# A graph layer on one core: the gathered node part P kept as f32 rows and split into three bf16 parts in the main loop

## The chip, the cores and the metric

The kernel runs on one core of a Trainium2 chip. The time is that of one execution on the device, in microseconds (us). The engines are TensorE (PE in the profile; PEld is its weight load), VectorE (DVE), ScalarE (ACT), GpSimd (POOL) and SyncE (SP). An engine name with a q behind it (SPq, ACTq) is that engine's sequencer while it issues a DMA. The 16 DMA engines are shared by the queues q0 (filled by POOL), q1 (by SP) and q10 (by ACT).

## What is computed

There are 6250 nodes with 128 features and 100000 edges, sorted by their target `dst`.

```
h    = relu(layernorm(x))
feat = concat(h[dst], h[src] - h[dst])
m    = relu(feat @ W1 + b1) @ W2 + b2
out  = x + (segment_max(m, dst), and 0 for a node without an edge)
```

With W1 = [Wa; Wb] the first product is h[dst] @ (Wa - Wb) + h[src] @ Wb. The kernel computes P = h @ (Wa - Wb) and Q = h @ Wb once for each node; an edge then needs P[dst] + Q[src].

## The kernel before

**Stages.** The nodes are read, normalised and turned (from the span's start to about 65 us); Q is computed and stored in the DRAM table `q_table`. Then comes the P stage: 13 batches b of 4 x 125 nodes (the last of 2 x 125), PE line 588. Then the main loop over 196 groups g of 512 edges.

**P stage.** The main loop has to bring P[dst] to the edges by a TensorE product with a one-hot matrix in bf16, and keeps f32 accuracy by splitting P into three bf16 parts (high, middle, low), whose sum is P. Before, the split is made once for each node in the P stage: ScalarE rounds the PSUM result to bf16 (L503), VectorE takes the rest (L753), ScalarE rounds the rest (L505), VectorE takes what is left (L756). SP then stores all three parts in `p_planes` (L250, L251: 336 KB and 39 KB for each batch), and issues a load of a row buffer `rowbuf` for the main loop behind it (L236, 256 KB each, eight in all). `p_part` has three slots (PS = 3), so batch b waits until the stores of batch b-3 have landed. After batch 2 ScalarE issues a copy of x to `out` (3125 KB, L436).

**Main loop.** For each group:
- POOL gathers the Q rows of the sources into the ring `G`, four indirect DMAs of 128 rows for each group (L307). `G` has 20 slots (RING); the first nine are filled ahead of it by another path. POOL may fill the slot of group g only when `gi_done` says that PE has added group g-20.
- SP loads the row buffer (L236), the 42 rows of P from the group's first target on (`p_win`, 126 rows of 128 bf16 numbers, L261) and 42 rows of x (L264), eight groups ahead (AHEAD).
- VectorE makes the one-hot matrix (`onehot`, L768), two groups ahead.
- PE: `broadcast_p` (L606) multiplies `p_win` with the one-hot matrix, `add_q` (L615) adds the gathered rows, `messages` (L621) multiplies with W2, `turn` (L627) transposes, `select` (L635) picks each node's last edge.
- ScalarE: `hidden` (L519, relu), `evacuate` (L525), `store_window` (L532), which first waits for the landing of the store before it.
- VectorE: `select_columns` (L774), `scan` (L785, running maximum), `one_hot` (L768), `finish` (L792 and L796).

The order on each engine is the order in which the code is written; every wait is a semaphore written by hand. POOL does nothing else than gather in the main loop.

```
broadcast_p(0)
for s in range(NG + 1):      # PE
    add_q(s); turn(s - 1); broadcast_p(s + 1); messages(s); select(s - 1)
```

Of the kernel before, what the change touches and what calls it, by code (L numbers as in the profile page):

```python
# [6 lines left out]
def gnn_kernel(nc, x, src, dst, w1, b1, w2, b2, out):  # L7
# [39 lines left out]
    AHEAD = 8  # L47
    QS = 3
# [8 lines left out]
    p_planes = nc.dram_tensor("p_planes", (N, 3, F), bf16, kind="Internal").ap()  # L57
# [7 lines left out]
    with ctx:  # L65
# [3 lines left out]
        def sem(name):  # L69
# [7 lines left out]
        iota_win = sb("iota_win", [P, 1], f32)  # L77
        iota_free_i = sb("iota_free_i", [P, WN], i32)
# [16 lines left out]
        p_part = sb("p_part", [NP, PS, BT, 3, F], bf16)  # L95
        p_rest = sb("p_rest", [NP, 2, BT, F], f32)
# [24 lines left out]
        p_win = sb("p_win", [KW, AHEAD, F], bf16)  # L121
# [25 lines left out]
            p_done p_hi p_sub p_mid p_lo  # L147
# [4 lines left out]
            slow_v slow_store slow_idx slow_gather slow_scatter slow_zero slow_table slow_rows slow_raw raw_ready  # L152
# [31 lines left out]
        def p_planes_stored(eng):  # L184
            for c in range(PS):
                eng.wait_ge(p_stored[c], 32 * uses(PS, c, NB))
# [22 lines left out]
        def _(sp):  # L209
# [32 lines left out]
            plane_nodes = p_planes.rearrange("(p t) a f -> p (t a f)", t=NT)  # L242
            for b in range(NB):
                n, c = tiles_of(b), b % PS
                sp.wait_ge(S_["p_hi"], b + 1)
                sp.wait_ge(S_["p_mid"], b + 1)
                sp.wait_ge(S_["p_lo"], b + 1)
                cols = slice(b * BT * 3 * F, (b * BT + n) * 3 * F)
                rows = p_part[:, c, 0:n, :, :].rearrange("p t a f -> p (t a f)")
                sp.dma_start(plane_nodes[0:NA, cols], rows[0:NA]).then_inc(p_stored[c], 16)  # L250
                sp.dma_start(plane_nodes[NA:NP, cols], rows[NA:NP]).then_inc(p_stored[c], 16)  # L251
# [14 lines left out]
            p_planes_stored(sp)  # L266
# [13 lines left out]
        def _(pool):  # L280
# [31 lines left out]
            def slow_setup():  # L312
# [7 lines left out]
                for table in (wide_out, p_table[0:N, :]):  # L320
                    pool.dma_start(table.rearrange("(p a) f -> p a f", p=NT),
                                   zeros[0:NT, :].rearrange("p (a f) -> p a f", a=1).to_broadcast([NT, NP, F])
                                   ).then_inc(S_["slow_zero"], 16)
                pool.dma_start(p_table[N:N + P, :], zeros[:, :]).then_inc(S_["slow_zero"], 16)
                pool.wait_ge(S_["slow_zero"], 48)
                p_planes_stored(pool)
                for a in range(3):
                    pool.dma_start(p_table[0:N, :].rearrange("(p t) f -> p t f", t=NT), p_planes[:, a, :].rearrange("(p t) f -> p t f", t=NT), accum_op=ALU.add, max_dma_last_dim=4000
                                   ).then_inc(S_["slow_table"], 16)
                    pool.wait_ge(S_["slow_table"], 16 * (a + 1))  # L330
# [65 lines left out]
            with pool.If(any_wide > 0):  # L396
# [9 lines left out]
                pool.wait_ge(S_["slow_zero"], 64)  # L406
# [7 lines left out]
        def _(act):  # L414
# [84 lines left out]
            for b in range(NB):  # L499
                n, c, k = tiles_of(b), b % PS, b % 2  # L500
                act.wait_ge(S_["p_done"], b + 1)
                wait(act, p_stored[c], 32 * (b // PS))
                act.activation(p_part[:, c, 0:n, 0, :], p_ps[k][0:NP, 0:n * F].rearrange("p (t f) -> p t f", f=F), ACT.Copy).then_inc(S_["p_hi"], 1)  # L503
                act.wait_ge(S_["p_sub"], b + 1)
# [325 lines left out]
```

## Time and profile before

| | us |
|---|---|
| median of 3 runs | 1015.35 (1013.79 to 1016.13) |
| the profiled execution | 1014.29 |
| its span in the trace | 1012.5 |
| busy: PE / POOL / DVE / ACT | 836.8 / 743.3 / 522.7 / 294.3 |
| mean time of one gather on POOL (L307, 748 of them) | 0.949 |

The profile shows one execution. Busy shares are means over stages with different limits, so each stage has to be read by itself: the timeline and the windows below do that. In a timeline row the brackets give the idle time before the instruction and what ended it; "issue" means that the engine waited for nothing that the profile shows.

### The profile page before, as it was taken

Reading aid. Unit: us, or ns where it says so; the run is one execution under the profiler, and the core shown is the slowest. Engines: PE = TensorE matmul, PEld = TensorE weight load, DVE = VectorE, ACT = ScalarE, POOL = GpSimd, SP = SyncE. Lnnn points to the kernel's source line nnn. Section 1 sums busy time; section 2 is a strip of 40 time slices with the busy share of each in tenths; the row PEclk is TensorE's granted clock in tenths of the full one; section 3 lists DMA queues with packets and bytes.
Section 4 is the critical chain, followed back from the end, with each engine's and each line's share of the span. In section 5 each row is a group of like instructions: output and inputs, shape, how many; then the busy total and the mean of one; then the engine's idle time right before and its main releaser. Section 6 shows DMA issues by size and latency. Waiting matters only on the chain.

```text
span 1012.5 us, 18154 instructions
## 1 busy us (share of the span) xinstructions
PE 836.8 (83%) x4872; PEld 559.4 (55%) x4872; DVE 522.7 (52%) x1291; ACT 294.3 (29%) x533; POOL 743.3 (73%) x791
## 2 busy tenths in 40 slices
PE   4673599999999999999878878878888888788785
PEld 3562366666666666666555545555555555455553
DVE  5872356556556556556544444444444544444443
ACT  4872322322322322332222222222222222222221
POOL 5767577777777777777777777777777777777773
PEclk9995699999999999999999999999998999999999
DMA  9539555555555555555544444444544444444431
GB/s 217 168 110 301 151 154 142 135 138 140 138 136 141 136 134 140 140 136 138 128 120 120 123 121 123 122 120 115 130 120 112 124 125 121 120 122 121 120 81 32
DMA packets 109176, 134.52 MB, mean 133 GB/s; under 512 B 50265, under 2 KB 67491, under 8 KB 108885
## 3 DMA queue, kind: packets, MB, share of 16 engines
q1 hardware_dynamic: 71642, 73.96, 27.5%
q0 software_dynamic: 25024, 51.30, 20.6%
q10 hardware_dynamic: 12408, 8.09, 2.7%
q8 instruction: 41, 0.67, 0.3%
q14 instruction: 61, 0.50, 0.2%
HBM read 120.63 MB, written 15.82 MB: 135 GB/s over the span
## 4 chain that ended last, share of the span: by engine, by line
POOL 35%; issue 20%; DMA 17%; PE 11%; DVE 8%; ACT 6%; ACTq 2%; SPq 0%; DVEq 0%; POOLq 0%
POOL G L307 35%; DMA out_dram<-res 9%; PE bank L621 7%; ACT H L519 4%; DMA p_planes<-p_part 3%; DMA G<-q_table,idx_all 3%; PE bank L615 2%; DVE onehot L768 2%; DVE res L796 2%; DVE t_win L792 2%; ACTq L529 1%; PE bank L635 1%; DMA end_row<-in_dst_dram 1%; DMA x_sb<-in_x_dram 1%; ACT ST L525 1%
## 5 line engine op out<-in xcount | busy, mean ns | idle before, releaser
L307 POOL DMA_INDIRECT G<-q_table,idx_all x748 | 709.9, 949 | 238.2 <-issue 223.9
L785 DVE TENSOR_TENSOR_SCAN S<-rowbuf,S,bank 128x512 f32<-128x512 bf16 x195 | 249.6, 1280 | 423.0 <-PE bank L621 421.3
L519 ACT ACTIVATE H<-bank,b_col 128x512 f32<-128x512 f32 x196 | 134.7, 687 | 660.1 <-PE bank L615 355.3
L615 PE MATMUL bank<-ident,G 128*128 128x128 f32 x1564 | 231.3, 292 | 86.6 <-DMA G<-q_table,idx_all 86.3
L615 PEld LDWEIGHTS bank<-ident,G 128*128 128x128 f32 x1564 | 193.8, 195 | 130.2 <-DMA G<-q_table,idx_all 106.4
L635 PEld LDWEIGHTS bank<-ST,L 128*42 128x42 f32 x1568 | 161.4, 118 | 152.7 <-ACT ST L525 144.4
L621 PE MATMUL bank<-H,w_sb 128*128 128x512 f32 x392 | 225.4, 658 | 23.2 <-ACT H L519 0.3
L635 PE MATMUL bank<-ST,L 128*42 128x129 f32 x1568 | 213.0, 278 | 0.7 <-ACT ST L525 0.7
L627 PE MATMUL bank<-ident,S 128*128 128x128 f32 x784 | 121.1, 278 | 0.5 <-DVE S L785 0.4
L525 ACT ACTIVATE ST<-bank 128x512 f32<-128x512 f32 x196 | 115.5, 589 | 4.0 <-PE bank L627 3.8
L621 PEld LDWEIGHTS bank<-H,w_sb 128*128 128x128 f32 x392 | 60.7, 193 | 97.9 <-ACT H L519 97.3
L627 PEld LDWEIGHTS bank<-ident,S 128*128 128x128 f32 x784 | 94.9, 145 | 0.9 <-DVE S L785 0.9
L606 PE MATMUL bank<-onehot,p_win 126*128 126x512 bf16 x196 | 77.0, 393 | 8.9 <-DMA p_win<-p_planes 8.9
L768 DVE TENSOR_SCALAR onehot<-rowbuf,iota_win 126x512 bf16<-126x512 bf16 x196 | 68.8, 351 | 0.0
L792 DVE SCALAR_TENSOR_TENSOR t_win<-b_rows,bank 42x128 f32<-42x128 f32 x196 | 65.7, 335 | 5.0 <-DMA x_win<-out_dram 5.0
L774 DVE TENSOR_TENSOR L<-bank,rel_last_col 128x168 f32<-128x168 f32 x196 | 62.2, 317 | 0.0
L796 DVE TENSOR_TENSOR res<-t_win,x_win 42x128 f32<-42x128 f32 x196 | 55.4, 282 | 6.8
L297 POOL DMA_INDIRECT G<-in_x_dram,idx_all x34 | 32.4, 954 | 15.6 <-issue 9.8
L588 PE MATMUL bank<-w_diff,hT_sb 128*125 128x128 f32 x100 | 17.3, 328 | 23.4 <-DVE p_rest L753 23.4
L561 PE MATMUL bank<-ident,S 125*128 125x125 f32 (+1 forms) x84 | 15.7, 317 | 21.0 <-DVE S L714 12.4
L588 PEld LDWEIGHTS bank<-w_diff,hT_sb 128*125 128x125 f32 x100 | 15.1, 231 | 25.4 <-ACT p_part L503 22.9
L606 PEld LDWEIGHTS bank<-onehot,p_win 126*128 126x128 bf16 x196 | 19.6, 100 | 9.5 <-issue 9.0
(73 smaller groups left out, 210.9 us busy)
## 6 DMA issues: line engine op xcount, KB each, us to landing
rowbuf<-rows_dram SPq DMA_DIRECT2D x196, 256.0 KB
G<-q_table,idx_all POOLq DMA_INDIRECT x748
p_win<-p_planes SPq DMA_DIRECT2D x196, 31.5 KB
out_dram<-res ACTq DMA_DIRECT2D x196, 21.0 KB
x_win<-in_x_dram SPq DMA_DIRECT2D x195, 21.0 KB
p_planes<-p_part SPq DMA_DIRECT2D x12, 336.0 KB
out_dram<-in_x_dram ACTq DMA_DIRECT2D x1, 3125.0 KB, 15.4
q_table<-q_rows SPq DMA_DIRECT2D x12, 224.0 KB
```

Of the source, the lines that this page charges most:

```text
L307: pool.indirect_dma_start(G[:, c, t, :], None, q_table[:, :], idx_of(g * GT + t)).then_inc(signal, 16)
L519: act.activation(H[:, g % 2, :], A_ps[g % 2][:, :], ACT.Relu, bias=b1_col[:, :]).then_inc(S_["h_done"], 1)
L525: act.activation(ST[:, g % 2, :, 0:F], ST_ps[:, :].rearrange("p (t f) -> p t f", f=F), ACT.Copy).then_inc(S_["st_evac"], 1)
L606: pe.matmul(A_ps[g % 2][:, :], p_win[:, g % AHEAD, :], onehot[:, g % 2, :], start=True, stop=False).then_inc(S_["px_done"], 1)
L615: i = pe.matmul(A_ps[g % 2][:, t * P:(t + 1) * P], G[:, g % RING, t, :], ident[:, :], start=False, stop=(t == GT - 1))
L621: pe.matmul(M_ps[:, :], w2_sb[:, :], H[:, g % 2, :], start=True, stop=True).then_inc(S_["m_done"], 1)
L627: i = pe.transpose(ST_ps[:, t * P:(t + 1) * P], S[:, g % 2, t * P:(t + 1) * P], ident[:, :])
L635: i = pe.matmul(sel_ps[g % 2][0:WN, 0:F + 1], L[:, g % 2, t, :], ST[:, g % 2, t, :], start=(t == 0), stop=(t == GT - 1))
L768: dve.tensor_scalar(onehot[:, g % 2, :], rowbuf[0:KW, g % AHEAD, 0, :], iota_win[0:KW, 0:1], None, ALU.is_equal).then_inc(S_["onehot_done" ...
L785: dve.tensor_tensor_scan(S[:, k, :], rowbuf[:, g % AHEAD, 1, :], M_ps[:, :], initial, ALU.add, ALU.max).then_inc(S_["scan_done"], 1)
L792: dve.scalar_tensor_tensor(t_win[:, k, :], b2_rows[0:WN, :], sel_ps[k][0:WN, F:F + 1], sel_ps[k][0:WN, 0:F], ALU.mult, ALU.add).then_inc(S ...
L796: dve.tensor_tensor(res[:, g % RS, :], t_win[:, k, :], x_win[:, g % AHEAD, :], ALU.add).then_inc(S_["res_done"], 1)
```

## The change

- The P stage computes P as before, but only copies the f32 result from PSUM to SBUF, the even batches on ScalarE (L503 of the changed kernel), the odd ones on VectorE (L774). SP stores 2 KB for each partition and batch in `p_table`, 224 KB and 26 KB for a batch. The separate path for groups that span more than 42 nodes reads this table directly; that path isn't taken with these inputs.
- In the main loop SP loads the group's 42 f32 rows three times over (`p_thrice`, 126 rows of 128 f32 numbers).
- For each group ScalarE rounds them to bf16 (`p_hi`, `high_parts`), VectorE subtracts that in the rows that are not the high one (`p_rest`, `rest_parts`), ScalarE rounds the result (`p_mid`, `middle_parts`), and VectorE subtracts that in the low rows and writes `p_win` in bf16 (`all_parts`). So each group has two more instructions on ScalarE and two more on VectorE, all of 126 x 128. They are written four and three groups ahead of the group at hand.
- PE's `broadcast_p` waits for `parts_done` where it waited for the landing of the window.
- Ahead of the main loop the parts of groups 0 to 2 and the rest of group 3 are made, and only behind them come the first two one-hot matrices.

```
-            p_planes_stored(sp)
+            p_table_stored(sp)
@@ SP, load_windows
-                wait(sp, "px_done", g - AHEAD + 1)
-                sp.dma_start(p_win[:, c, :], p_planes[bass.ds(base, WN), :, :].rearrange("n a f -> (n a) f")).then_inc(win_in[c], 16)
+                wait(sp, "rest_done", g - AHEAD + 1)
+                sp.dma_start(p_thrice[:, c, :],
+                             p_table[bass.ds(base, WN), :].rearrange("n (a f) -> n a f", a=1).to_broadcast([WN, 3, F])).then_inc(win_in[c], 16)
@@ ScalarE
+            def high_parts(g):
+                act.wait_ge(win_in[g % AHEAD], 16 * (g // AHEAD + 1))
+                wait(act, "rest_done", g - 1)
+                act.activation(p_hi[:, g % 2, :], p_thrice[:, g % AHEAD, :], ACT.Copy).then_inc(S_["hi_done"], 1)
+            def middle_parts(g):
+                act.wait_ge(S_["rest_done"], g + 1)
+                wait(act, "parts_done", g - 1)
+                act.activation(p_mid[:, g % 2, :], p_rest[:, g % 2, :], ACT.Copy).then_inc(S_["mid_done"], 1)
...
+            for g in range(3):
+                high_parts(g)
+                middle_parts(g)
+            high_parts(3)
             for s in range(NG + 2):
                 if s < NG:
                     hidden(s)
                 if 1 <= s <= NG:
                     evacuate(s - 1)
+                if s + 3 < NG:
+                    middle_parts(s + 3)
+                if s + 4 < NG:
+                    high_parts(s + 4)
@@ PE
-                pe.wait_ge(win_in[g % AHEAD], 16 * (g // AHEAD + 1))
+                pe.wait_ge(S_["parts_done"], g + 1)
@@ VectorE
+            def rest_parts(g):
+                dve.wait_ge(S_["hi_done"], g + 1)
+                wait(dve, "mid_done", g - 1)
+                dve.scalar_tensor_tensor(p_rest[:, g % 2, :], p_hi[:, g % 2, :], not_hi[0:KW, 0:1], p_thrice[:, g % AHEAD, :],
+                                         ALU.mult, ALU.add).then_inc(S_["rest_done"], 1)
+            def all_parts(g):
+                dve.wait_ge(S_["mid_done"], g + 1)
+                wait(dve, "px_done", g - PW + 1)
+                dve.scalar_tensor_tensor(p_win[:, g % PW, :], p_mid[:, g % 2, :], is_lo[0:KW, 0:1], p_rest[:, g % 2, :],
+                                         ALU.mult, ALU.add).then_inc(S_["parts_done"], 1)
...
+            for g in range(3):
+                rest_parts(g)
+                all_parts(g)
+            rest_parts(3)
             one_hot(0)
             one_hot(1)
...
+                if s + 3 < NG:
+                    all_parts(s + 3)
+                if s + 4 < NG:
+                    rest_parts(s + 4)
```

The order of VectorE at the entry of the main loop, before: the one-hot matrices of groups 0 and 1 follow the P stage.

```order
L756 TENSOR_TENSOR p_part<-p_rest,p_part 125x2x128
L762 COPY bank<-iota_free 128x42
L768 TENSOR_SCALAR onehot<-rowbuf,iota_win 126x512 x2
L774 TENSOR_TENSOR L<-bank,rel_last_col 128x168
L785 SCALAR_TENSOR_TENSOR S<-rowbuf,bank 128x512
```

The same place of VectorE in the changed kernel:

```order
L779 COPY bank<-iota_free 128x42
L808 SCALAR_TENSOR_TENSOR p_rest<-p_hi,not_hi,p_thrice 126x128
L814 SCALAR_TENSOR_TENSOR p_win<-p_mid,is_lo,p_rest 126x128
L808 SCALAR_TENSOR_TENSOR p_rest<-p_hi,not_hi,p_thrice 126x128
L814 SCALAR_TENSOR_TENSOR p_win<-p_mid,is_lo,p_rest 126x128
L808 SCALAR_TENSOR_TENSOR p_rest<-p_hi,not_hi,p_thrice 126x128
L814 SCALAR_TENSOR_TENSOR p_win<-p_mid,is_lo,p_rest 126x128
L808 SCALAR_TENSOR_TENSOR p_rest<-p_hi,not_hi,p_thrice 126x128
L785 TENSOR_SCALAR onehot<-rowbuf,iota_win 126x512 x2
L791 TENSOR_TENSOR L<-bank,rel_last_col 128x168
```

Seven instructions stand ahead of the first one-hot matrix, and the last of them needs the window of group 3.

VectorE in one round of the main loop, before (from one scan to the next):

```order
L785 SCALAR_TENSOR_TENSOR S<-rowbuf,S,bank 128x512
L768 TENSOR_SCALAR onehot<-rowbuf,iota_win 126x512
L792 SCALAR_TENSOR_TENSOR t_win<-b_rows,bank 42x128
L796 TENSOR_TENSOR res<-t_win,x_win 42x128
L774 TENSOR_TENSOR L<-bank,rel_last_col 128x168
```

The same round in the changed kernel:

```order
L802 SCALAR_TENSOR_TENSOR S<-rowbuf,S,bank 128x512
L785 TENSOR_SCALAR onehot<-rowbuf,iota_win 126x512
L821 SCALAR_TENSOR_TENSOR t_win<-b_rows,bank 42x128
L825 TENSOR_TENSOR res<-t_win,x_win 42x128
L814 SCALAR_TENSOR_TENSOR p_win<-p_mid,is_lo,p_rest 126x128
L808 SCALAR_TENSOR_TENSOR p_rest<-p_hi,not_hi,p_thrice 126x128
L791 TENSOR_TENSOR L<-bank,rel_last_col 128x168
```

The two new instructions stand between `res` and `L`, behind the scan.

ScalarE in one round of the changed kernel; before, the two middle rows aren't there:

```order
L517 ACTIVATE H<-bank,b_col 128x512
L533 ACTIVATE ST<-bank 128x4x128
L527 ACTIVATE p_mid<-p_rest 126x128
L522 ACTIVATE p_hi<-p_thrice 126x128
L537 TENSOR_LOAD base_c
```

The new pair stands between the evacuation and the store of the window.

## Rows read from the trace of the kernel before

**Rows 1.** Timeline of POOL: start, duration, instruction, idle before and releaser.
```profile
109.68 0.94 POOL L307 DMA_INDIRECT G<-q_table,idx_all  x1 [0.30 <-issue]
117.59 0.94 POOL L307 DMA_INDIRECT G<-q_table,idx_all  x1 [6.96 <-PE bank L615]
...
996.68 0.94 POOL L307 DMA_INDIRECT G<-q_table,idx_all  x1 [0.30 <-issue]
```
**Rows 2.** Windows: stretch, us, busy of the engines, PE clock, DMA share, GB/s.
```profile
68.00:72.00 4.00, 2.22 (x16) 1.90 (x16) 2.61 (x5) 2.23 (x4) 3.09 (x4) 1.00 0.61 197
...
90.00:112.00 22.00, 10.17 (x52) 8.98 (x52) 11.26 (x20) 9.89 (x18) 15.74 (x17) 0.66 0.89 284
150.00:400.00 250.00, 242.22 (x1434) 158.30 (x1434) 145.07 (x311) 73.54 (x126) 189.20 (x200) 1.00 0.55 138
560.00:960.00 400.00, 325.36 (x1842) 211.85 (x1843) 186.18 (x403) 94.78 (x160) 302.43 (x320) 0.97 0.47 121
```
**Rows 3.** Timeline of one round of the loop (PE, ScalarE, VectorE), and PE's last `add_q`.
```profile
210.29 1.12 PE L621 MATMUL bank<-H,w_sb 128*128 128x512 f32 x2
...
213.55 0.69 ACT L519 ACTIVATE H<-bank,b_col 128x512 f32<-128x512 f32 x1 [2.83 <-DVE res L796]
...
214.29 1.13 PE L621 MATMUL bank<-H,w_sb 128*128 128x512 f32 x2
...
215.45 1.28 DVE L785 TENSOR_TENSOR_SCAN S<-rowbuf,S,bank 128x512 f32<-128x512 bf16 x1 [1.67 <-PE bank L621]
...
999.85 1.16 PE L615 MATMUL bank<-ident,G 128*128 128x128 f32 x8 [0.56 <-DMA G<-q_table,idx_all]
```
**Rows 4.** Chain that ended last, from the P stage to the loop: start, us, piece.
```profile
73.99 16.56 DMA p_planes<-p_part
...
110.24 2.67 DMA p_planes<-p_part
...
113.88 1.75 DMA p_win<-p_planes
...
115.88 0.59 PE bank L606
```
**Rows 5.** Timeline of ScalarE: the first rounding of P, and the copy of x.
```profile
66.27 0.60 ACT L503 ACTIVATE p_part<-bank 125x512 bf16<-125x512 f32 x1 [0.28 <-PE bank L588]
...
72.20 0.63 ACTq L436 DMA_DIRECT2D out_dram<-in_x_dram  x1
```
**Rows 6.** Timeline of SP's sequencer: the load of the fourth window.
```profile
119.58 0.36 SPq L261 DMA_DIRECT2D p_win<-p_planes  x1
```
**Rows 7.** Groups of instructions by shape: count, busy us, mean ns, idle before.
```profile
L756 DVE TENSOR_TENSOR p_part<-p_rest,p_part 125x512 bf16<-125x512 f32 x12 | 8.3, 692 | 8.3 <-ACT p_part L505 8.3
L756 DVE TENSOR_TENSOR p_part<-p_rest,p_part 125x256 bf16<-125x256 f32 x1 | 0.4, 426 | 0.5 <-ACT p_part L505 0.5
L505 ACT ACTIVATE p_part<-p_rest 125x512 bf16<-125x512 f32 x12 | 7.6, 629 | 10.2 <-DVE p_rest L753 10.2
L505 ACT ACTIVATE p_part<-p_rest 125x256 bf16<-125x256 f32 x1 | 0.4, 416 | 0.5 <-DVE p_rest L753 0.5
```
**Rows 8.** Timeline of VectorE in the P stage and in one round of the loop.
```profile
66.36 1.22 DVE L744 SCALAR_TENSOR_TENSOR rel_last<-rowpack,change 98x1024 f32<-98x1024 bf16 x1
...
68.88 0.69 DVE L756 TENSOR_TENSOR p_part<-p_rest,p_part 125x512 bf16<-125x512 f32 x1 [0.69 <-ACT p_part L505]
...
70.86 0.69 DVE L756 TENSOR_TENSOR p_part<-p_rest,p_part 125x512 bf16<-125x512 f32 x1 [0.69 <-ACT p_part L505]
...
781.50 0.33 DVE L768 TENSOR_SCALAR onehot<-rowbuf,iota_win 126x512 bf16<-126x512 bf16 x1
```
**Rows 9.** Timeline of POOL at the same places.
```profile
68.70 0.94 POOL L307 DMA_INDIRECT G<-q_table,idx_all  x1 [0.30 <-issue]
...
71.19 1.17 POOL L307 DMA_INDIRECT G<-q_table,idx_all  x1 [0.30 <-issue]
...
781.57 1.08 POOL L307 DMA_INDIRECT G<-q_table,idx_all  x1 [0.30 <-issue]
```

More of the change, by code:

```diff
@@ L77, in gnn_kernel @@
         iota_win = sb("iota_win", [P, 1], f32)
+        part = sb("part", [P, 1], f32)
+        not_hi = sb("not_hi", [P, 1], f32)
+        is_lo = sb("is_lo", [P, 1], f32)
         iota_free_i = sb("iota_free_i", [P, WN], i32)
@@ L120, in gnn_kernel @@
         G = sb("G", [P, RING, GT, F], f32)
-        p_win = sb("p_win", [KW, AHEAD, F], bf16)
+        p_thrice = sb("p_thrice", [KW, AHEAD, F], f32)
+        p_hi = sb("p_hi", [KW, 2, F], bf16)
+        p_rest = sb("p_rest", [KW, 2, F], f32)
+        p_mid = sb("p_mid", [KW, 2, F], bf16)
+        p_win = sb("p_win", [KW, PW, F], bf16)
         rowbuf = sb("rowbuf", [P, AHEAD, 2, GE], bf16)
@@ L146, in gnn_kernel @@
             sqrt_warm stats_done mv_done sqrt_done rstd_done shift_done h_dve h_act transp_done hT_done q_done q_evac raw_evac
-            p_done p_hi p_sub p_mid p_lo
+            p_done p_evac part_ready hi_done rest_done mid_done parts_done
             src_f_dve src_f_act src_T idx_ready base_c_ready dve_row change_ready rows_ready rel_last_ready wide_ready
@@ L240, in _ @@
             sp.dma_start(rows_dram[:, :], rowpack[:, :, :, :].rearrange("r u a e -> r (u a e)")).then_inc(S_["rows_stored"], 16)
[L242 removed]
+            p_nodes = p_table[0:N, :].rearrange("(p t) f -> p t f", t=NT)
             for b in range(NB):
                 n, c = tiles_of(b), b % PS
[L245 to L251, printed above, removed]
+                sp.wait_ge(S_["p_evac"], b + 1)
+                rows = p_rows[:, c, 0:n * F].rearrange("p (t f) -> p t f", f=F)
+                sp.dma_start(p_nodes[0:NA, b * BT:b * BT + n, :], rows[0:NA]).then_inc(p_stored[c], 16)
+                sp.dma_start(p_nodes[NA:NP, b * BT:b * BT + n, :], rows[NA:NP]).then_inc(p_stored[c], 16)
                 if b == 1:
@@ L318, in chain @@
                     pool.wait_ge(S_["slow_v"], v[0])
[L320 to L323, printed above, removed]
+                pool.dma_start(wide_out.rearrange("(p a) f -> p a f", p=NT),
+                               zeros[0:NT, :].rearrange("p (a f) -> p a f", a=1).to_broadcast([NT, NP, F])).then_inc(S_["slow_zero"], 16)
                 pool.dma_start(p_table[N:N + P, :], zeros[:, :]).then_inc(S_["slow_zero"], 16)
[L325 to L330, printed above, removed]
+                pool.wait_ge(S_["slow_zero"], 32)
+                p_table_stored(pool)
                 pool.wait_ge(S_["rel_T"], 2)
@@ L499, in _ @@
             for b in range(NB):
[L500 to L504, printed above, removed]
-                act.activation(p_part[:, c, 0:n, 1, :], p_rest[:, k, 0:n, :], ACT.Copy).then_inc(S_["p_mid"], 1)
+                if b % 2 == 0:
+                    n, c, k = tiles_of(b), b % PS, b % 2
+                    act.wait_ge(S_["p_done"], b + 1)
+                    wait(act, p_stored[c], 32 * (b // PS))
+                    wait(act, "p_evac", b)
+                    act.activation(p_rows[:, c, 0:n * F], p_ps[k][0:NP, 0:n * F], ACT.Copy).then_inc(S_["p_evac"], 1)
                 if b == 2:
@@ L584, in _ @@
                 n, par = tiles_of(b), b % 2
-                wait(pe, "p_hi", b - 1)
-                wait(pe, "p_sub", b - 1)
+                wait(pe, "p_evac", b - 1)
                 for t in range(n):
@@ L602, in broadcast_p @@
             def broadcast_p(g):
-                pe.wait_ge(win_in[g % AHEAD], 16 * (g // AHEAD + 1))
+                pe.wait_ge(S_["parts_done"], g + 1)
                 pe.wait_ge(S_["onehot_done"], g + 1)
                 wait(pe, "h_done", g - 1)
-                pe.matmul(A_ps[g % 2][:, :], p_win[:, g % AHEAD, :], onehot[:, g % 2, :], start=True, stop=False
+                pe.matmul(A_ps[g % 2][:, :], p_win[:, g % PW, :], onehot[:, g % 2, :], start=True, stop=False
                           ).then_inc(S_["px_done"], 1)
@@ L668, in _ @@
             dve.reduce_sum(iota_win[:, :], thirds[:, :], AX.X).then_inc(S_["dve_init"], 1)
+            dve.wait_ge(S_["dve_init"], 6)
+            dve.scalar_tensor_tensor(part[:, :], iota_win[:, :], -3.0, iota_part[:, :], ALU.mult, ALU.add).then_inc(S_["part_ready"], 1)
+            dve.wait_ge(S_["part_ready"], 1)
+            dve.tensor_scalar(not_hi[:, :], part[:, :], 0.5, -1.0, ALU.is_ge, ALU.mult)
+            dve.tensor_scalar(is_lo[:, :], part[:, :], 1.5, -1.0, ALU.is_ge, ALU.mult).then_inc(S_["part_ready"], 1)
             dve.wait_ge(S_["src_in"], 48)
```

30 lines of the change are left out of this document (13 added, 17 removed).

## The prediction

> **What bounds the kernel now.** I read the timeline of POOL first, because POOL does nothing but gather. Apart from the fixed 0.30 us between two gathers it waits for PE once, for 6.96 us: the ring is full behind the gather at 109.68, and the next starts at 117.59, when PE has added group 0 [rows 1]. From there POOL doesn't stop again: 879.1 us for the 703 gathers up to that at 996.68 are 1.250 us each [rows 1], and the stretch from 560 to 960 holds 320 gathers in 400 us, the same pace [rows 2]. So a group costs POOL 5.00 us. PE, while it works off the 20 groups of lead, needs 4.00 us for one (210.29 to 214.29) [rows 3] and is 97% busy from 150 to 400; from 560 on it is 81% busy [rows 2] and waits for gathers. The end of the kernel is thus set by POOL: the moment of its release (117.59), plus its gathers, plus a tail that the change leaves alone. Two things can move it: the time at which `add_q(0)` is done, and the length of a gather. More work for PE, ScalarE or VectorE in the loop can't, as long as a group takes less than (999.85 - 115.88) / 195 = 4.53 us: PE starts the loop at 115.88 [rows 4] and adds its last gathers at 999.85 [rows 3].
>
> What sets `add_q(0)`? The chain goes through the stores of P, of which one, behind the copy of x, takes 16.56 us and the last 2.67, then the load of the first window, then PE at 115.88 [rows 4]. The DMA engines are 89% busy from 90 to 112 [rows 2], so this stage is bound by DMA traffic, not by the rounding chain on ScalarE and VectorE.
>
> **The change, part by part.**
>
> *P stage, fewer bytes.* P's stores shrink from 4.8 MB (12 x 375 KB and a half) to 3.2 MB. At the 284 GB/s of that stretch [rows 2] the missing 1.6 MB is 5.6 us.
>
> *P stage, copy of x earlier.* It is issued at 72.20 [rows 5], behind three batches of a chain of four operations. Now three batches need one copy each: ScalarE at 66.27, where its first rounding stood [rows 5], VectorE once it is free at 67.58 [rows 8], ScalarE again, some 0.6 us each. So the issue moves to about 68.9, 3.3 us earlier. The DMA engines were 61% busy from 68 to 72 [rows 2], so this fills 0.39 x 3.3 = 1.3 us of empty DMA time, and at most all 3.3. Together the last store lands 6.9 to 8.9 us earlier. Stores also wait for each other's slots (the copy of batch 5 for that store of 16.56 us), and a landing has a fixed part that doesn't shrink (2.67 us for the last, the smallest [rows 4]); so I take 7.3. Outer bounds: 4, if the stage proves bound by landings rather than bytes, and 13, if the shorter evacuation also removes the waits for slots.
>
> *Entry of the loop, four windows instead of one.* Before, PE starts when window 0 has landed; the one-hot matrices were long made. Now VectorE makes them only behind `rest_parts(3)`, which needs window 3. SP issues windows 0 and 3 at 113.88 and 119.58 [rows 4, 6]: 5.70 us later. Behind it come one rounding on ScalarE, one operation on VectorE and one one-hot matrix. Neither shape is in the trace; from 512 and 256 columns a line gives 0.31 us for 128 columns on ScalarE and 0.29 on VectorE [rows 7]. The matrix is 0.33 [rows 8]. Sum 6.6 us. If the load with twice the bytes lands later, it's a few tenths more; less than 6.3 isn't possible by these rows.
>
> *Together.* `add_q(0)` moves by 6.6 - 7.3 = -0.7 us, and with it the release of POOL. The bounds: +2.6 (stores 4 earlier) and -6.4; a gain ends anyway at 6.7, since then the ring is never full (109.68 + 1.25 = 110.93 against 117.59 [rows 1]).
>
> *Main loop, more work beside POOL.* VectorE gets 2 x 0.29 = 0.6 us for each group and idles 1.67 us before its scan [rows 3]. ScalarE gets 0.6 us between evacuation and store; it idles 2.83 us before `hidden` [rows 3], which holds the store's issue too. `p_win` is made three groups ahead. SP's load of a window now waits for `rest_done` of the group eight before, which comes some three rounds sooner than the product it waited for, so nothing behind it in SP's queue gets later; it moves 63 KB instead of 31.5, while the DMA engines are 55% busy [rows 2]. PE keeps 4.0 us, and even 4.5 would be hidden by POOL.
>
> *Main loop, gathers stretched by VectorE.* This is the one way in which loop work reaches POOL. The gather at 71.19 takes 1.17 us instead of 0.94: VectorE's L756, with both sources in SBUF, had run since 70.86 and ended at 71.55, 0.36 after the gather's start. The gather at 781.57 takes 1.08 beside a one-hot matrix that ends at 781.83. In both the surplus is the time from some 0.12 us after the gather's start to VectorE's end. Not stretched is the gather at 68.70: L756 starts 0.18 us behind it and lies inside it [rows 8, 9]. So a gather suffers if at its 0.12 us point a VectorE operation on SBUF alone is well under way. The two new operations are of this kind, 392 in all, 0.29 us long. Counting the second half of each as dangerous (0.14 us, a mean surplus of 0.07, one gather each 1.25 us): 392 x 0.14 / 1.25 x 0.07 = 3.1 us. The trace says that this is rather high: from 560 to 960 the gathers last 302.43 / 320 = 0.945 us, so the one-hot matrix and `res`, also two operations on SBUF alone for each group, cost under 1 us in 80 groups. I take 2.5, with 0 below and, above, 392 x 0.29 / 1.25 x 0.145 = 13.2 us, if any overlap from the operation's first moment on counts. The Trainium skill (SBUF — State Buffer, "SBUF: two separate sides") says that VectorE and GpSimd share a pair of SBUF ports as an exclusive lock which whoever starts first holds for its whole instruction, for a VectorE operation with two SBUF inputs against a GpSimd operation that reads SBUF. That the pair is held shows in these rows; the gather at 68.70, beside which L756 ran its full 0.69 us, speaks against the whole instruction. By the words "whole instruction" the sum would come to the 13.2.
>
> **Sum.** 1014.29 (profiled execution, span 1012.5) - 0.7 + 2.5 = 1016.1. The median lies 1.1 above the profiled execution, and the same step gives 1017.1 from there; I forecast the middle, 1016.6.
>
> **The rivals.**
> 1. *Stretched gathers dominate* (ends slower). The new operations' place relative to the gathers isn't random: a round of 5.00 us is four gathers long, so a hit can repeat. For it: POOL is the bound without a gap, so each surplus counts in full. Against it: the cheap one-hot matrices. Price 6 to 13 us, time 1020 to 1027. It decides from about 4 us on, that is 10 ns for each new operation. The rule of the Trainium skill's page named above, a lock for the whole instruction, would end here.
> 2. *Later start* (slower). The stores land only 4 us earlier, since each waits for a landing [rows 4]; the windows still cost 6.6. Start 2.6 later, with the stretches 1019 to 1020.
> 3. *The stall disappears* (faster). The shorter evacuation keeps the DMA queue full, stores land 11 to 13 us earlier, POOL's stall falls from 6.7 to 0.3 to 2 us. With the stretches: 1014.3 - 5.5 + 2.5 = 1011.
> 4. *The loop becomes the bound.* The chain from `hi` over `rest` and `mid` to `p_win` crosses engines four times; if it or ScalarE's wait for the store's landing pushes a round over 4.5 us, each tenth costs 20 us. Against it: the parts are made three rounds ahead. Price 10 us and more.
>
> **How the numbers follow.** About 0.2% (2 us) is what a measurement of this kernel can tell from no change. Forecast 0.47, its own range 1013.5 to 1018.5 (start -3 to +1.5, stretches 1 to 4), of which 0.04 lies beyond +0.2%. Rival 1: 0.25. Rival 2: 0.09. Rival 3: 0.15. Rival 4: 0.04. Faster 0.15, same 0.43, slower 0.04 + 0.25 + 0.09 + 0.04 = 0.42. The range 1010.5 to 1023 takes in rival 3's middle, rival 2 and half of rival 1 and leaves out under 2 in 10.
>
> **What would show it.** The last store of P should land near 105.6, SP's first window be issued near 106.6, the first `add_q` end near 116.6 instead of 117.3, and POOL's one long idle time be some 6.3 us. The gathers' mean in 560 to 960 should rise from 945 to about 949 ns; 960 or more speaks for rival 1. PE's round in 150 to 400 should stay at 4.0 us; over 4.5 is rival 4. An idle time of POOL under 2 us is rival 3. Wrong would also be a gather that stretches for a reason other than VectorE, or a tail behind the last gather that isn't some 16 us.

## The result, and the profile after

The changed kernel takes 1043.39 us (median, 1040.25 to 1044.12) against 1015.24 before: ratio 1.0273, 95% interval 1.0248 to 1.0298. It is 28 us slower, where 1.4 was forecast, and lies outside the range. The profiled execution has 1044.04 us and a span of 1042.2.

POOL's timeline of the changed kernel, as in [rows 1]:

```profile
107.97 0.95 POOL L311 DMA_INDIRECT G<-q_table,idx_all  x1 [0.30 <-issue]
116.30 0.95 POOL L311 DMA_INDIRECT G<-q_table,idx_all  x1 [7.38 <-PE bank L629]
...
1026.51 0.95 POOL L311 DMA_INDIRECT G<-q_table,idx_all  x1 [0.30 <-issue]
```

POOL is released at 116.30 instead of 117.59, 1.3 us earlier, and starts its last gather 29.8 us later. Behind it the tail is 15.7 us, as before (15.8). So the whole loss, 31.1 us, lies between the release and the last gather, and POOL never waits for PE there beyond its fixed 0.30 us. The gathers themselves got longer: on the page the 748 of them have 739.2 us busy and a mean of 988 ns, against 709.9 and 949. The windows say where, as in [rows 2]:

```profile
90.00:102.00 12.00, 3.75 (x29) 3.08 (x28) 1.59 (x3) 2.36 (x5) 8.93 (x11) 0.83 0.79 265
...
150.00:400.00 250.00, 242.34 (x1443) 159.10 (x1441) 177.31 (x438) 97.40 (x248) 192.97 (x188) 1.00 0.52 143
560.00:960.00 400.00, 317.25 (x1811) 205.58 (x1809) 224.38 (x553) 124.08 (x314) 304.56 (x314) 0.97 0.45 125
```

From 150 to 400 a gather lasts 192.97 / 188 = 1.026 us against 0.946 (189.20 / 200), which is 0.080 x 188 = 15.1 us in this stretch alone. From 560 to 960 it is 0.970 against 0.945, 7.8 us. PE is as busy from 150 to 400 as before, and its round is still 4.00 us.

The loss has two parts. Taking for each gather what it lasts over 0.944 us, less the same sum in the kernel before, 18.3 us are lost up to 412 us and 12.8 behind it. Up to there PE works off its lead and VectorE's scans follow each other each 4.00 us. Then the lead is used up, PE waits for gathers, and the scans come 4.0 to 9.2 us apart:

```profile
410.06 1.28 DVE L802 TENSOR_TENSOR_SCAN S<-rowbuf,S,bank 128x512 f32<-128x512 bf16 x1 [1.14 <-PE bank L635]
415.12 1.28 DVE L802 TENSOR_TENSOR_SCAN S<-rowbuf,S,bank 128x512 f32<-128x512 bf16 x1 [2.20 <-PE bank L635]
419.73 1.28 DVE L802 TENSOR_TENSOR_SCAN S<-rowbuf,S,bank 128x512 f32<-128x512 bf16 x1 [1.74 <-PE bank L635]
```

POOL and VectorE around two gathers of the first part:

```profile
200.13 1.19 POOL L311 DMA_INDIRECT G<-q_table,idx_all  x1 [0.30 <-issue]
201.63 0.95 POOL L311 DMA_INDIRECT G<-q_table,idx_all  x1 [0.30 <-issue]
202.88 0.95 POOL L311 DMA_INDIRECT G<-q_table,idx_all  x1 [0.30 <-issue]
204.13 1.20 POOL L311 DMA_INDIRECT G<-q_table,idx_all  x1 [0.30 <-issue]
...
208.14 1.19 POOL L311 DMA_INDIRECT G<-q_table,idx_all  x1 [0.30 <-issue]
```

```profile
203.91 0.34 DVE L814 SCALAR_TENSOR_TENSOR p_win<-p_mid,is_lo,p_rest 126x128 bf16<-126x128 bf16 x1
204.17 0.34 DVE L808 SCALAR_TENSOR_TENSOR p_rest<-p_hi,not_hi,p_thrice 126x128 f32<-126x128 bf16 x1
204.44 0.32 DVE L791 TENSOR_TENSOR L<-bank,rel_last_col 128x168 f32<-128x168 f32 x1
...
207.91 0.34 DVE L814 SCALAR_TENSOR_TENSOR p_win<-p_mid,is_lo,p_rest 126x128 bf16<-126x128 bf16 x1
208.17 0.34 DVE L808 SCALAR_TENSOR_TENSOR p_rest<-p_hi,not_hi,p_thrice 126x128 f32<-126x128 bf16 x1
```

From one stretched gather to the next there are 4.00 us: 200.13, 204.13, 208.14. That is PE's round, and it holds through nearly the whole stretch: of the 187 gathers that start from 150 to 400, 61 last over 1.0 us, and there are 62 rounds. Take the gather at 204.13: 0.12 us after its start VectorE is in the new pair, and the surplus of 0.25 us ends with the pair, at 204.51. Three gathers take 3.75 us, so in a round of 4.00 the next candidate would come 0.25 us earlier relative to VectorE than the last one did. It is stretched by just this 0.25 and so starts the next round from the same place. While the rounds stay at 4.00 us, the stretch doesn't depend on chance and isn't a mean: the gather is **caught**, round after round, if the part of VectorE's work that holds it is longer than the 0.25 us by which it slips. I call these 0.25 us the slip, and the steady hold capture.

The entry of the loop, as in [rows 4] (chain that ended last), and SP's issues as in [rows 6]:

```profile
71.47 14.89 DMA p_table<-p_rows
...
99.71 2.65 DMA p_table<-p_rows
...
103.37 1.05 SPq L264
...
111.06 2.40 DMA p_thrice<-p_table
...
114.58 0.58 PE bank L620
```

The stores are done at 102.36 (before 112.91), PE starts at 114.58 (before 115.88). Both steps behind the forecast -0.7 were off, and nearly cancelled.

### The profile page after: what moved, and what is told of

The parts are those of the page before. It is cut to its first block, busy times and chain, and to the rows that moved or that the text cites. A ratio compares the mean times of both kernels' runs of the same rounds, so it can differ in the third digit from the quotient of the medians.

```text
span 1042.2 us, 19447 instructions
## 1 busy us (share of the span) xinstructions
PE 835.3 (80%) x4872; PEld 555.8 (53%) x4872; DVE 611.7 (59%) x1666; ACT 361.3 (35%) x906; POOL 772.7 (74%) x791
## 4 chain that ended last, share of the span: by engine, by line
POOL 43%; issue 22%; PE 9%; DMA 9%; DVE 8%; ACT 6%; SPq 1%; ACTq 0%; DVEq 0%; POOLq 0%
POOL G L311 43%; PE bank L635 7%; ACT H L517 4%; DMA out_dram<-res 3%; DMA p_table<-p_rows 3%; DVE onehot L785 2%; DVE t_win L821 2%; DMA G<-q_table,idx_all 2%; DVE res L825 1%; PE bank L629 1%; DMA end_row<-in_dst_dram 1%; DMA x_sb<-in_x_dram 1%; ACT ST L533 1%; PE bank L577 1%; DVE p_rest L808 0%
## 5 line engine op out<-in xcount | busy, mean ns | idle before, releaser
L311 POOL DMA_INDIRECT G<-q_table,idx_all x748 | 739.2, 988 | 237.7 <-issue 224.3
L808 DVE SCALAR_TENSOR_TENSOR p_rest<-p_hi,not_hi,p_thrice 126x128 f32<-126x128 bf16 x196 | 66.0, 337 | 10.2 <-ACT p_hi L522 10.2
L814 DVE SCALAR_TENSOR_TENSOR p_win<-p_mid,is_lo,p_rest 126x128 bf16<-126x128 bf16 x196 | 65.9, 336 | 1.3 <-ACT p_mid L527 1.1
L785 DVE TENSOR_SCALAR onehot<-rowbuf,iota_win 126x512 bf16<-126x512 bf16 x196 | 66.2, 338 | 0.0
L522 ACT ACTIVATE p_hi<-p_thrice 126x128 bf16<-126x128 f32 x196 | 60.2, 307 | 10.1 <-DMA p_thrice<-p_table 10.1
L527 ACT ACTIVATE p_mid<-p_rest 126x128 bf16<-126x128 f32 x196 | 60.5, 309 | 1.4 <-DVE p_rest L808 1.4
```

The lines of the kernel that those rows point to most:

```text
L311: pool.indirect_dma_start(G[:, c, t, :], None, q_table[:, :], idx_of(g * GT + t)).then_inc(signal, 16)
L785: dve.tensor_scalar(onehot[:, g % 2, :], rowbuf[0:KW, g % AHEAD, 0, :], iota_win[0:KW, 0:1], None, ALU.is_equal).then_inc(S_["onehot_done" ...
L808: dve.scalar_tensor_tensor(p_rest[:, g % 2, :], p_hi[:, g % 2, :], not_hi[0:KW, 0:1], p_thrice[:, g % AHEAD, :], ALU.mult, ALU.add).then_i ...
```

## The experiments

The theory formed on this trace: capture, as above. Rivals: plain overlap (each new operation costs by its own length, wherever it stands), and something else in the main loop than VectorE (the doubled window load).

**e1, e2, e3, e4.** In e1 `L` moves between the two new operations:

```
+            select_columns(0)
...
                 if s + 3 < NG:
                     all_parts(s + 3)
+                if s + 1 < NG:
+                    select_columns(s + 1)
                 if s + 4 < NG:
                     rest_parts(s + 4)
```

> The changed kernel, with VectorE's comparison for the next group (L, which has a source in PSUM) moved between the two new operations; nothing is left out. Theory (capture): a PE round is 4.00 us, three gathers are 3.75, so each round the fourth gather arrives 0.25 us earlier relative to VectorE; the run of two back-to-back operations on SBUF alone (0.6 us) blocks it until the run ends, which is more than the 0.25, so the gather is caught in every round. Apart, each operation endangers less than 0.25 us (0.34 less the some 0.15 to 0.19 at its start), the gather slips past: stretches fall from 32 us to under 6, time 1015 to 1020. Rival A (plain overlap: each operation costs by its own length wherever it stands): no change, 1041 to 1045. Rival B (the doubled window load and SP's longer issue slow the gathers, not VectorE): no change, 1041 to 1045.

In e2 `p_rest` lies in PSUM:

```
-        p_rest = sb("p_rest", [KW, 2, F], f32)
+        p_rest = bank[5][0:KW, 0:2 * F].rearrange("p (k f) -> p k f", f=F)
```

> The changed kernel with p_rest in PSUM, so that the operation that writes p_win has one source in PSUM and only the one that writes p_rest reads SBUF alone; nothing is left out. Capture: one operation of 0.34 us endangers under 0.25 us, so 1014 to 1019. Rival A: half of the 31 us is left, 1028 to 1031. Rival B: no change, 1041 to 1045.

In e3 the second source of the other operation is there too:

```
+        p_three = bank[4][0:KW, 2 * F:4 * F].rearrange("p (k f) -> p k f", f=F)
...
+                act.activation(p_three[:, g % 2, :], p_thrice[:, g % AHEAD, :], ACT.Copy)
...
-                dve.scalar_tensor_tensor(p_rest[:, g % 2, :], p_hi[:, g % 2, :], not_hi[0:KW, 0:1], p_thrice[:, g % AHEAD, :],
+                dve.scalar_tensor_tensor(p_rest[:, g % 2, :], p_hi[:, g % 2, :], not_hi[0:KW, 0:1], p_three[:, g % 2, :],
```

> As e2, and ScalarE also copies the f32 window into PSUM (one more ScalarE operation for each group), so that neither new VectorE operation has two sources in SBUF. Capture and rival A: stretches back to those of the kernel before (1 us), so the time is that of before less the 1.3 us of the earlier start, 1012 to 1016. Rival B: 1041 to 1045.

In e4 the order at the entry changes:

```
             for g in range(3):              # ScalarE
                 high_parts(g)
                 middle_parts(g)
+                if g == 1:
+                    hidden(0)
...
             for g in range(3):              # VectorE
                 rest_parts(g)
                 all_parts(g)
+                if g < 2:
+                    one_hot(g)
             rest_parts(3)
-            one_hot(0)
-            one_hot(1)
```

> The changed kernel with another order at the entry of the loop alone: the one-hot matrices of groups 0 and 1 stand behind the parts of their own group, and ScalarE does the first relu before the windows 2 and 3. PE can add group 0 once window 0 has landed, some 7 us earlier. All theories: POOL's idle time falls from 7.4 us to about 0.3 to 1, and the end comes 6 to 7 us earlier, 1036 to 1038, if nothing but POOL's release counts there; if it stays at 1043, the start is not on the path.

| | us | ratio to before, 95% interval |
|---|---|---|
| e1, L between the two | 1037.92 | 1.0219 (1.0196 to 1.0243) |
| e2, p_rest in PSUM | 1020.35 | 1.0047 (1.0033 to 1.0061) |
| e3, a PSUM source in both | 1013.56 | 0.9983 (0.9972 to 0.9994) |
| e4, entry | 1039.78 | 1.0234 (1.0215 to 1.0253) |

e3 settles which instructions cost the 31 us: with one source of each operation in PSUM the whole loss is gone, although ScalarE does one operation more and the window load is unchanged, so the load is out. Its windows read like those of before (gathers 0.946 and 0.942 us):

```profile
150.00:400.00 250.00, 242.34 (x1443) 159.10 (x1441) 178.83 (x438) 107.75 (x310) 189.19 (x200) 1.00 0.56 147
560.00:960.00 400.00, 327.07 (x1843) 212.62 (x1844) 226.63 (x556) 139.71 (x400) 302.44 (x321) 0.96 0.49 127
```

e2 speaks against plain overlap (1028 to 1031): one operation with two SBUF sources is left, and only 5 us, a little over the range of the capture theory (1014 to 1019). But e1 missed clearly. Its timelines of POOL and VectorE:

```profile
204.46 1.20 POOL L311 DMA_INDIRECT G<-q_table,idx_all  x1 [0.30 <-issue]
...
208.46 1.20 POOL L311 DMA_INDIRECT G<-q_table,idx_all  x1 [0.30 <-issue]
```

```profile
204.50 0.34 DVE L814 SCALAR_TENSOR_TENSOR p_win<-p_mid,is_lo,p_rest 126x128 bf16<-126x128 bf16 x1
204.76 0.32 DVE L791 TENSOR_TENSOR L<-bank,rel_last_col 128x168 f32<-128x168 f32 x1
205.00 0.33 DVE L808 SCALAR_TENSOR_TENSOR p_rest<-p_hi,not_hi,p_thrice 126x128 f32<-126x128 bf16 x1
```

The capture is the same, 0.25 us in each 4.00, and now ends with `p_win` alone (204.84). Either `res`, which stands right ahead of it, belongs to the run, or one such operation is enough. e5 to e7 ask that. At the entry POOL idled in e4 for 1.7 and 2.2 us beyond the fixed 0.30, where the changed kernel has one idle time of 7.1; but e4's stretches in the profiled execution were some 3 us more, and its interval overlaps that of the change (1.0248 to 1.0298). Its time is above the expected 1036 to 1038. So e4 alone doesn't decide; e13 does.

**e5, e6, e7, e8.** e5 puts a one-column copy from PSUM ahead of each new operation; the others are the kernel before with one more VectorE instruction:

```
+            def separate(i):
+                dve.tensor_copy(tiny[:, i % 8:i % 8 + 1], bank[4][:, 0:1])
...
+                    separate(2 * s)
                     all_parts(s + 3)
...
+                    separate(2 * s + 1)
                     rest_parts(s + 4)
```

> The changed kernel with two more VectorE instructions for each group, copies of one column that read PSUM: one between res and p_win, one between p_win and p_rest. Nothing else moves and nothing is left out. Capture: res, p_win and p_rest were one uninterrupted run on SBUF alone; cut into three, none endangers 0.25 us, so the lock is lost: stretches 3 to 8 us, 1015 to 1022, though VectorE has more to do. Plain overlap: no gain, 1041 to 1046.

```
+            def extra(k):          # e6; 320 columns in e7 and e8
+                dve.scalar_tensor_tensor(dc[0:KW, k, 0:128], da[0:KW, 0:128], -1.0, da[0:KW, 0:128], ALU.mult, ALU.add).then_inc(S_["extra"], 1)
...
                     select_columns(s)
+                    extra(s % 2)
                     scan(s)
```

> The kernel before with one more VectorE instruction for each group, of the new kind (two SBUF sources, 126x128 f32, on scratch data), between L and the scan, both of which have a source in PSUM. Capture: it stands alone and endangers some 0.15 us, less than 0.25: 1015 to 1020, and under a third of the rounds from 150 to 400 have a stretched gather. Plain overlap: half of the 31 us, 1028 to 1032.

> As e6, with 320 columns in place of 128 (some 0.54 us, so it endangers about 0.35 to 0.4, over 0.25). Capture: every round from 150 to 400 has one gather stretched by 0.25 us (16 us there), and some 5 to 10 more later: 1034 to 1042. Without capture, in proportion to the dangerous length alone, a third of the rounds would have a stretched gather, by 0.2 us at a mean: 1022 to 1030.

```
                     broadcast_p(s + 1)
+                    for _ in range(2):     # e8; 4 in e9 and e11
+                        pe.matmul(bank[5][:, :], p_win[:, (s + 1) % AHEAD, :], onehot[:, (s + 1) % 2, :], start=True, stop=True)
```

> As e7, and PE multiplies the window with the one-hot matrix twice more for each group into an unused bank, which makes its round some 4.4 us instead of 4.0. Then the gathers slip by 4.4 - 3.75 = 0.65 to 0.7 us for each round instead of 0.25, more than the some 0.4 us that VectorE's operation endangers, so it can't hold them. Capture: about a third of PE's rounds from 150 to 400 have a stretched gather instead of all, and the time falls below that of e7, 1020 to 1030, though PE has more to do. Otherwise: as e7 or later.

| | us | ratio to before, 95% interval |
|---|---|---|
| e5, separated | 1047.02 | 1.0304 (1.0265 to 1.0344) |
| e6, one of 128 columns | 1039.64 | 1.0243 (1.0211 to 1.0274) |
| e7, one of 320 columns | 1047.17 | 1.0306 (1.0268 to 1.0345) |
| e8, e7 and two products | 1053.97 | 1.0388 (1.0358 to 1.0419) |

e5 and e6 missed, and the length I had given to the dangerous part fell with them. e6 is the cleanest case: one instruction of 0.27 us, with PSUM work on both sides, costs 25 us. First its windows, then POOL and VectorE:

```profile
150.00:400.00 250.00, 242.21 (x1437) 158.44 (x1435) 155.91 (x376) 74.06 (x126) 192.91 (x188) 1.00 0.53 134
```

```profile
206.51 1.20 POOL L309 DMA_INDIRECT G<-q_table,idx_all  x1 [0.30 <-issue]
...
210.52 1.20 POOL L309 DMA_INDIRECT G<-q_table,idx_all  x1 [0.30 <-issue]
```

```profile
206.62 0.27 DVE L806 SCALAR_TENSOR_TENSOR dc<-da 126x128 f32<-126x128 f32 x1
```

0.12 us after the gather's start is 206.63, the very beginning of the instruction, and the surplus lasts to its end (206.89). So the whole instruction is dangerous, not its second half. The longest gather of the trace from 130 to 990 (the view of one line: min, median, max ns) tells how much an instruction can hold; for the changed kernel, e1, e2, e6 and e7:

```profile
L311 POOL DMA_INDIRECT G<-q_table,idx_all x665: 941/947/1467, 129.6 to 988.6; - x167
```

```profile
L311 POOL DMA_INDIRECT G<-q_table,idx_all x668: 941/947/1211, 130.2 to 989.4; - x167
```

```profile
L311 POOL DMA_INDIRECT G<-q_table,idx_all x685: 940/944/1189, 129.2 to 989.5; - x172
```

```profile
L309 POOL DMA_INDIRECT G<-q_table,idx_all x669: 940/945/1251, 129.5 to 989.4; - x168
```

```profile
L309 POOL DMA_INDIRECT G<-q_table,idx_all x664: 940/944/1448, 129.6 to 989.7; - x166
```

Less the usual 0.944, that is 0.523 us in the changed kernel, 0.267 in e1, 0.245 in e2, 0.307 in e6, 0.504 in e7. The slip, taken to the nanosecond, is 4.003 - 3 x 1.249 = 0.256 (a gather of 0.944 and the fixed 0.305 behind it). e2 lies just under it and isn't caught: 5 of its gathers from 150 to 400 last over 1.0 us. e1 lies just above and has 62, e6 and e7 have 63 each. And e7, which can hold twice as much as needed, stretches by the same 0.25 from 150 to 400 (193.01 us for 188 gathers) as e6: what a captured gather loses is the slip, not VectorE's length. e7 came out above its range (1034 to 1042) because of what follows behind 412 us. There the rounds are irregular, nothing is captured, and the length does count: e7 loses 14.9 us there, e6 7.4. e8 missed because its round hardly grew. The two products filled a wait of PE, the round became 4.04 us, and the stretch followed it:

```profile
205.46 1.24 POOL L309 DMA_INDIRECT G<-q_table,idx_all  x1 [0.30 <-PE bank L617]
...
209.50 1.25 POOL L309 DMA_INDIRECT G<-q_table,idx_all  x1 [0.30 <-issue]
```

4.04 - 3.75 = 0.29, and the surplus is 0.30.

**e9, e10, e11.** With the length known, the round is changed (e9: e6 with four products in place of e8's two; e11: the four products without the VectorE instruction), and the instruction (e10: e6 with 32 columns).

> As e6 (the kernel before with one more VectorE instruction of two SBUF sources, 126x128, for each group), and PE multiplies the window with the one-hot matrix four more times for each group into an unused bank. The first two of these fill PE's wait for ScalarE, as e8 showed (its round was 4.04 us), the others make the round about 4.45 to 4.5 us. Revised theory (capture, with a longer dangerous length than thought: the traces of e6 show 0.31 us for this instruction, from its very start to its end): gathers now slip by 4.48 - 3.75 = 0.73 us for each round, more than 0.31, and can't be held: of the rounds from 150 to 400 about a quarter have a stretched gather, not all, and the end comes 8 us or more ahead of e6, at 1022 to 1031, though PE works more. Plain overlap without capture: as e6, 1038 to 1041.

> As e6 with 32 columns in place of 128. The instruction then takes some 0.17 us and endangers about 0.21, under the 0.256 by which a gather slips in each round. Capture: no hold; stretches 3 to 6 us instead of 25, 1016 to 1021. In proportion to the dangerous length (0.21 of 0.31): 1030 to 1033.

> The control of e9: the kernel before with the same four products for each group and no additional VectorE instruction. If PE's longer round (4.45 to 4.5 us) is still hidden by POOL's 5.0, the time is that of before within 2 us, 1013 to 1018.

| | us | ratio to before, 95% interval |
|---|---|---|
| e9, e6 and four products | 1031.85 | 1.0151 (1.0134 to 1.0168) |
| e10, one of 32 columns | 1015.20 | 0.9998 (0.9988 to 1.0008) |
| e11, four products alone | 1017.39 | 1.0009 (1.0000 to 1.0019) |

The same VectorE instruction costs 25 us at a round of 4.00 and 14.5 us (1031.85 - 1017.39) at one of 4.48, so PE's added work makes the kernel 8 us faster than e6. e9 is just above its range. Why more than half of the cost is left, where a quarter of the rounds was expected, is seen in e9's POOL and scans:

```profile
211.57 1.15 POOL L309 DMA_INDIRECT G<-q_table,idx_all  x1 [0.30 <-issue]
...
220.52 1.16 POOL L309 DMA_INDIRECT G<-q_table,idx_all  x1 [0.30 <-issue]
```

```profile
204.89 1.28 DVE L789 TENSOR_TENSOR_SCAN S<-rowbuf,S,bank 128x512 f32<-128x512 bf16 x1 [1.94 <-PE bank L623]
209.37 1.28 DVE L789 TENSOR_TENSOR_SCAN S<-rowbuf,S,bank 128x512 f32<-128x512 bf16 x1 [1.94 <-PE bank L623]
```

Two rounds are 8.96 us, seven gathers 8.74: a slip of 0.22, under the 0.3 that the instruction holds. The gathers are caught again, once in two rounds: from 150 to 400, 28 of them are stretched, by 0.217 us at a mean, 6.1 us in all, against e6's 63 by 0.256, 16.1 us. The larger part of the 14.5 us, 8.4, is lost behind 412 us. And e10, whose instruction still takes 0.17 us, costs nothing at all; it is even under its range.

**e13, e14, e15, e16.** What was left open: the start, the length between 32 and 128 columns, and the second SBUF source by itself. e13 is e3 with e4's order. (e12 was its first form and has no result: ScalarE's copy for group 2 waited for the first `L`, which VectorE makes only behind the parts of group 2, so the two waited for each other.) In e14 VectorE makes the parts of group 2 and the rest of group 3 behind the first scan; with this order ScalarE's copy can wait for the first `L`, and does:

```
-            for g in range(3):
+            for g in range(2):
                 rest_parts(g)
                 all_parts(g)
-                if g < 2:
-                    one_hot(g)
-            rest_parts(3)
+                one_hot(g)
...
+                if s == 0:
+                    rest_parts(2)
+                    all_parts(2)
+                    rest_parts(3)
```

> e3 (both new operations with a source in PSUM) with the entry of e4. POOL idled 3.9 us at the entry of e4 (1.7 and 2.2) against 6.3 in e3; with the stretches gone the end should come 2 to 3 us before e3: 1009 to 1012. If the start weren't on the path, 1013 to 1014.

> As e13, and VectorE makes the parts of group 2 and the rest of group 3 only behind the first scan, so that the scan doesn't wait for the windows 2 and 3 and POOL's second idle time at the entry (2.2 us in e4) goes: 1007 to 1010.

e15 is e6 with 64 columns; e16 has two such instructions behind `res`, each with `bank[5][0:KW, 0:128]` in place of the second `da`.

> As e6 and e10, with 64 columns (some 0.21 us). By capture the time depends only on whether the dangerous length passes 0.256 us: if it grows with the instruction's length from its very start (0.27 us give 0.31, so 0.21 give 0.25) it stays just below, 1016 to 1022, with under a third of the rounds from 150 to 400 hit; if there is a fixed part that 32 columns don't have, every round is hit, 1036 to 1041.

> The kernel before with two more VectorE instructions back to back behind res for each group, 126x128 f32 on scratch data like the changed kernel's, but each with one source in PSUM. If it is the second SBUF source that holds the gathers, no stretch is added and the time is that of before, 1013 to 1018; if VectorE's additional work or its SBUF writes count, 1030 to 1045.

| | us | ratio to before, 95% interval |
|---|---|---|
| e13 | 1010.14 | 0.9942 (0.9927 to 0.9958) |
| e14 | 1009.18 | 0.9932 (0.9915 to 0.9949) |
| e15 | 1014.59 | 0.9993 (0.9982 to 1.0003) |
| e16 | 1015.71 | 1.0002 (0.9992 to 1.0013) |

e13 is 3.4 us faster than e3, so the start is on the path. e14 beats both kernels, by 6 us (before) and 34 (after); that it beats e13 too isn't shown, their intervals overlap. The idle time that e14 was to remove is still there, 2.40 us where e13 has 2.22:

```profile
118.01 0.95 POOL L312 DMA_INDIRECT G<-q_table,idx_all  x1 [0.30 <-issue]
121.36 0.94 POOL L312 DMA_INDIRECT G<-q_table,idx_all  x1 [2.40 <-PE bank L635]
```

e16 adds two VectorE operations of 128 columns for each group, as the changed kernel does, writes at least as much to SBUF, and costs nothing: it is the second source in SBUF that counts. e15 too costs nothing, but its instruction doesn't lie just below the slip, as I had expected: beside it no gather got longer than 1.077 us, which the kernel before shows as well. Two gathers of e15 (64 columns) and one of e6 (128 columns), each with the VectorE instruction beside it, show more:

```profile
710.86 1.04 POOL L309 DMA_INDIRECT G<-q_table,idx_all  x1 [0.30 <-issue]
710.87 0.21 DVE L806 SCALAR_TENSOR_TENSOR dc<-da 126x64 f32<-126x64 f32 x1
...
625.57 0.94 POOL L309 DMA_INDIRECT G<-q_table,idx_all  x1 [0.30 <-issue]
625.66 0.21 DVE L806 SCALAR_TENSOR_TENSOR dc<-da 126x64 f32<-126x64 f32 x1
```

```profile
844.87 1.25 POOL L309 DMA_INDIRECT G<-q_table,idx_all  x1 [0.30 <-issue]
845.02 0.27 DVE L806 SCALAR_TENSOR_TENSOR dc<-da 126x128 f32<-126x128 f32 x1
```

At 710.86 the instruction starts 0.01 us behind the gather's start and stretches it. At 625.57 it starts 0.09 behind, runs over the 0.12 us point all the same, and stretches nothing. At 844.87 the longer one starts 0.15 behind and still holds the gather to its own end. The most that the short ones held is 0.10 us (64 columns) and 0.06 (32).

## Why the prediction was wrong

**What bounds the kernel: right.** POOL's gathers set the end; PE's round stayed at 4.00 us, and neither ScalarE's nor VectorE's load did harm (rival 4 is out; e16, e11).

**Start of the loop: right in sum by luck, wrong in both terms.** The stores ended 10.6 us earlier (112.91 to 102.36), where I took 7.3. The copy of x was issued at 67.47 instead of 72.20, so 4.7 us earlier and not 3.3; with the 5.6 for the bytes that makes 10.3. How much each gave isn't shown by a run of its own. The entry cost 114.58 - 102.36 = 12.2 us against 3.0 before, so 9.2 where I had 6.6. I had taken SP's pace from the old window load; the issue of the new one takes 0.92 to 1.05 us on SP instead of 0.36 to 0.40, so a window comes each 2.5 us instead of 1.9, and it lands 2.40 us after issue instead of 1.75. Together -1.3 (forecast -0.7).

**Gathers stretched by VectorE: this is the step that failed.** The mechanism was named, with its direction, and 2.5 us were given to it, 13.2 at most; it cost 31.1 (by the trace: 29.8 + 1.3). Two parts of the working were wrong.
- "Counting the second half of each as dangerous" and drawing the level from the cheap one-hot matrices. An operation of this shape holds a gather from its beginning (e6), 0.25 to 0.31 us alone, and the two new ones stand back to back and act as one block: 0.52 us (1.467 - 0.944). The mean surplus grows with the square of this length. Even by chance it would be 0.52 x 0.52 / (2 x 1.25) = 0.108 us for each round, 21 us for 196 rounds (an estimate from this trace), above my whole range. The one-hot matrix, a single-source operation, had shown at most 0.13 (1.077 us, the longest gather of before from 130 to 990).
- "392 x 0.14 / 1.25 x 0.07", the product of a chance and a mean surplus. Up to 412 us gathers and VectorE don't meet by chance: three gathers fit in a round with 0.256 us to spare, and an operation that holds at least that long catches one in every round. Rival 1 said that a hit can repeat, but for the 5.00 us round, which comes later, and priced it as plain overlap. The price of capture is the slip times the number of rounds, 0.25 x 62 = 15.5 us from 150 to 400 alone, whatever the operation's length; by chance it would be 0.108 x 62 = 6.7. Behind 412 us chance with the right length fits: 0.108 x 123 = 13.3 us estimated, 12.8 lost. For e6 the same working gives 0.31 x 0.31 / 2.5 x 122 = 4.7 where 7.4 were lost, so it is rough.

Of the rivals, the sign and the place were those of rival 1, at a price over twice its upper end. The Trainium skill's rule (SBUF — State Buffer, "SBUF: two separate sides") is an exclusive lock between a VectorE operation with two SBUF inputs and a GpSimd operation that reads SBUF, held for the whole instruction. e3, e16 and e6 agree with it for 126x128: two SBUF sources stretch the gather, up to 0.307 us beside an instruction of 0.27, one in PSUM doesn't. I had discounted it for one gather (68.70) beside which nothing happened; there L756 had only begun after the 0.12 us point, so it couldn't speak against it. Against its words that the one that starts first gets the lock stand two things: in e6 an instruction that starts 0.15 us behind the gather holds it, and in e15 one that starts 0.09 us behind stretches nothing.

The range failed with it: its end was made of chance means with too short a length, and in the part with a fixed rhythm no chance mean holds.

## What to carry to other kernels

If GpSimd issues gathers without a gap and is the bound, look at VectorE operations with two SBUF sources beside it before anything else: moving one source of each to PSUM was worth 30 us here (after to e3), and halving the one added instruction to 64 columns 25 us (e6 to e15). When two engines run loops of their own with fixed periods, compare the remainder of one period in the other with the length for which one blocks the other; if the block is longer, count one block in each round, of the size of the remainder, as long as both periods hold, and multiply chances only where they don't. Count operations that stand back to back as one block: its price by chance grows with the square of its length. And where a load changes its shape, take its issue time as open: 126 rows took SP 0.36 us in bf16, one after the other in DRAM, and 0.92 in f32, each row read three times. Which of the two differences did it wasn't tried.

## What the runs showed of the hardware, not expected

- A captured gather is stretched by the slip, not by the length of the blocking instruction: 0.25 us beside instructions of 0.27, 0.34 and 0.47 us, 0.30 when the round was 4.04 us, 0.21 once in two rounds at 4.48.
- A held gather is stretched to the end of the VectorE instruction: the surplus is the time from 0.12 us after the gather's start to that end, within 0.01 us for every gather of e6 (97) and e1 (93) that lasts over 1.0 us beside such an instruction.
- The length for which one instruction of this kind holds a gather isn't proportional to its duration: 0.31 us of 0.27 (128 columns), 0.50 of 0.47 (320), but 0.10 of 0.21 (64) and 0.06 of 0.17 (32). The latest start, counted from the gather's, that still held it differs: 0.16 us with 128 and 320 columns in e6 and e7, 0.02 and 0.01 with 64 and 32, 0.03 for e2's `p_rest` and 0.05 for e1's `p_win`. With 64 columns a start 0.15 us behind gave a small stretch again, up to 0.04. Why it differs was not settled. Nor was it whether `res`, on 42 partitions, holds a gather at all: in the kernel before it starts 0.09 to 0.16 us behind 38 gathers and stretches none, and nearer starts don't occur.
- A one-column copy from PSUM between two such instructions doesn't free the gather: e5's longest is 1.595 us, longer than without the copies (1.467). Beside it `p_win` starts at 693.91 and lasts 0.33 us, the copy starts at 694.17 and `p_rest` at 694.24, so the copy leaves no time between the two.
- Issue on SP of a DMA of 126 rows of 512 bytes whose source repeats each row three times: 0.92 us, against 0.36 for 126 rows of 256 bytes without a repeat.
